# Two heads in the two 64-row halves of TensorE, their maxima placed by DMA, and the split of the maxima on GpSimd

## The chip, the cores and the metric

The kernel runs on the 8 cores of one Trainium2 chip. A core (NeuronCore) has TensorE (PE, the matmul array), VectorE (DVE), ScalarE (ACT), GpSimd (POOL) and SyncE (SP, which here only issues DMAs), an on-chip memory (SBUF) and the banks into which TensorE writes (PSUM). The metric is the device time of the slowest core in microseconds. The batch of 16 is cut over the cores, two batches ("a" and "b", `b` = 0 and 1) on each, and the cores don't talk to each other.

## The reference

A decoder of four blocks on x (16 x 256 x 128), with a context of 1601 rows of 128 for each batch. Cut to what matters:

```python
def _mha(q_in, kv_in, wq, bq, wk, bk, wv, bv, wo, bo):       # 16 heads of 8
    scores = jnp.einsum('bhqd,bhkd->bhqk', Q, K) / math.sqrt(dk)
    probs = jax.nn.softmax(scores, axis=-1)
    attn = jnp.einsum('bhqk,bhkd->bhqd', probs, V)
    return attn.transpose(0, 2, 1, 3).reshape(B, Sq, D) @ wo + bo

# block 0: self-attention (part 0), cross-attention (part 1), relu feed-forward
# block 1: causal self-attention (part 2), cross-attention (part 3), relu feed-forward
# block 2: cross-attention with a key mask (part 4), layer norm
# block 3: linear attention with elu features over the same context, layer norm
x = _L0_xattn_ref(ctx_1024, x, ...)
x = _L1_xattn_ref(x, ctx_1024, ...)
x = _L2_xattn_ref(x, ctx_1024, mask_BxS2_ff1, ...)
x = _L3_xattn_ref(x, ctx_1024, ctx_1024, ...)
```

The work is in the five softmax attentions: parts 0 and 2 with 256 keys, parts 1, 3 and 4 with 1601. The softmax takes the true row maximum away.

## The kernel before

An attention of one part for one batch is a *job*. Its 16 heads go in 8 pairs and 4 *quads* (two pairs). A head has only 8 dimensions. To keep float32 precision in bf16 matmuls, queries and keys are split into three bf16 parts each, and the products of parts that matter are six, so one head takes 6 x 8 = 48 contraction rows (`HEAD_ROWS`). The rows are laid out by a round trip through DRAM: `qstore`/`kstore` write the parts, `qspread`/`kspread` read them back into `qx` and `kx`.

In `kx` a pair of heads lies in rows 0 to 95. In `qx` each head has a column block of its own in which the rows of the other head of the pair are zero. Rows 96 to 98 (`MAX_ROW`) hold the negated row maximum of the query in three bf16 parts, against ones in `kx`; rows 99 to 101 (`MASK_ROW`) hold ones in `qx` against the mask of part 4 in `kx`. So a score comes out of TensorE with its maximum already subtracted, and ScalarE applies only the exponential.

A job has these tasks, each of which names the engine steps in `stages`:

- `mx`, `mxt` (L1073): scores of 128 queries by 512 keys (or 65 at the end) for the two heads of a pair, into two of three `work` banks; VectorE takes the maximum of each bank (L1344, L1338). A long job has 96 banks of 512 in 4 quads, that is 12 `mx` tasks of two banks in a quad.
- `nm` (L1356 to L1371): VectorE joins the partial maxima of a quad and splits them into three bf16 parts, four small instructions of 128 x 8.
- `mt` (L1103): eight small matmuls turn the parts into rows 96 to 98 of two banks; ScalarE copies them into `qx` (L1209, twice).
- `st` (L1004): a *step*, two tiles of 128 keys by the 512 queries of two heads; ScalarE takes the exponential (L1189) of all 128 x 1024 into `probs`, with 6 slots.
- `pv` (L1025): probabilities by values, four heads in the four 32-column strips of the array, summed in `out_bank`; `qc` copies a quad's sums out (L1203).
- then the output product, layer norms (`ln`, `nl`: VectorE and GpSimd) and the feed-forward.

GpSimd splits the long keys (`ksplit`) and issues their `kstore` and `kspread`. `kspread` is 2.4 MB in two DMAs and may start only after the last scores of the job that used this `kx` before.

`make_plan` walks through all tasks once, when the program is built, with the costs of `stages` and a few urgencies, and gives one list, `PLAN`. Each engine then executes its part of the list in order, and semaphores tie the engines together. The list thus sets the order on every queue: a TensorE instruction that waits holds back all behind it. Maxima run a quad ahead of the exponentials (two slots for each kind of job), and the two batches overlap.

At the start, rows 96 to 127 of every `kx` are filled by DMAs on SyncE from a prepared block of `hid` (`clear`, L925: 800 KB each for the long keys), and `qx` is zeroed by VectorE and GpSimd. Before part 4, VectorE zeroes the maxima rows again (L1383).

## Time and profile before

| | us |
|---|---|
| three runs | 796.94, 798.23, 799.23 (median 798.23) |
| the profiled execution: span of its slowest core | 797.5 |
| spans of the 8 cores | 789.4 to 797.5 |
| TensorE busy | 674.8 (85%) |
| VectorE busy | 562.6 (71%) |
| ScalarE busy | 457.2 (57%) |
| GpSimd busy | 132.2 (17%) |

The page gives the profiled execution by its span and no other time of its own. The span runs from the first to the last instruction of a core; the median of the runs is 0.7 us above it. "Busy" is the time in which an engine executes, overlapping instructions counted once. A matmul's row is longer than the time until the next can follow it, since its end is modelled and matmuls overlap; the pace is read from where the next group starts.

### The profile page before, as it was taken

How to read it: one execution, taken by the hardware profiler on the slowest of the kernel's cores; microseconds unless marked ns; L12 is line 12 of the kernel's file. 1: busy time of each engine (PE TensorE's matmuls, PEld its weight loads, DVE VectorE, ACT ScalarE, POOL GpSimd, SP SyncE). 2: the span in 40 equal slices, each digit the busy share in tenths (PEclk: the TensorE clock that was granted, in tenths of full speed). 3: DMA queues.
4: the chain of work that ended last, by engine and by line, in shares of the span. 5: the costliest groups of instructions: out<-in, count | busy, mean ns of one | idle time of the engine just before them, and what ended most of it. 6: DMA issues, size and time to landing. Idle time of an engine off the chain costs nothing.

```text
span 797.5 us, 13987 instructions; the slowest of 8 cores (789.4 to 797.5 us)
## 1 busy us (share of the span) xinstructions
PE 674.8 (85%) x5356; PEld 299.3 (38%) x5356; DVE 562.6 (71%) x1138; ACT 457.2 (57%) x599; POOL 132.2 (17%) x182
## 2 busy tenths in 40 slices
PE   4575657999999999927799989999999899998982
PEld 2333322333354354323354433543335334332321
DVE  4532849888878977216876888868887887889804
ACT  3253420687776666811276747766776576765780
POOL 4423420032013300000000350107000220000000
PEclk8877866899999999976599999999999999999995
DMA  6899760503071600080220150643109120000000
GB/s 154 194 160 194 159 123 0 192 5 124 2 120 46 199 5 2 20 145 0 60 62 1 53 154 1 105 128 101 44 17 154 42 41 1 1 2 7 2 1 7
DMA packets 36103, 56.40 MB, mean 71 GB/s; under 512 B 2248, under 2 KB 29482, under 8 KB 35908
## 3 DMA queue, kind: packets, MB, share of 16 engines
q0 software_dynamic: 5280, 29.69, 18.3%
q1 hardware_dynamic: 30470, 24.89, 12.4%
q10 hardware_dynamic: 288, 0.95, 0.4%
q8 instruction: 42, 0.69, 0.4%
q14 instruction: 23, 0.19, 0.1%
HBM read 33.02 MB, written 20.54 MB: 67 GB/s over the span
## 4 chain that ended last, share of the span: by engine, by line
PE 44%; DVE 13%; ACT 4%; issue 3%; DMA 3%; POOL 0%; DVEq 0%; POOLq 0%; SPq 0%; ACTq 0%
PE out_bank L1025 13%; PE score L1004 12%; PE work L1073 11%; DVE part_max L1344 6%; DMA qx<-q_parts 2%; ACT probs L1189 2%; ACT qx L1209 2%; PE work L1090 1%; PE score L1008 1%; PE work L1137 1%; PE work L1144 1%; PE work L1055 1%; PE work L1103 1%; PE work L1131 1%; PE work L1110 1%
## 5 line engine op out<-in xcount | busy, mean ns | idle before, releaser
L1344 DVE TENSOR_REDUCE part_max<-work 128x1 f32<-128x512 f32 x576 | 367.0, 684 | 91.1 <-PE work L1073 88.2
L1189 ACT ACTIVATE probs<-score 128x1024 f32<-128x1024 f32 (+1 forms) x344 | 338.5, 1022 | 137.7 <-PE score L1004 120.3
L1073 PE MATMUL work<-kx,qx 96*128 96x512 bf16 (+4 forms) x896 | 233.0, 347 | 49.7 <-DMA qx<-q_parts 17.9
L1004 PE MATMUL score<-qx,kx 128*128 128x512 bf16 (+1 forms) x688 | 203.6, 394 | 5.6 <-ACT qx L1209 3.6
L1025 PE MATMUL out_bank<-probs,vx 128*9 128x256 f32 (+1 forms) x2752 | 188.8, 386 | 1.3 <-ACT probs L1189 1.1
L1073 PEld LDWEIGHTS work<-kx,qx 96*128 96x128 bf16 (+1 forms) x896 | 71.4, 101 | 183.0 <-issue 71.1
L1025 PEld LDWEIGHTS out_bank<-probs,vx 128*9 128x9 f32 (+1 forms) x2752 | 60.4, 90 | 101.3 <-issue 59.4
L1004 PEld LDWEIGHTS score<-qx,kx 128*128 128x128 bf16 (+1 forms) x688 | 64.4, 102 | 81.7 <-issue 14.7
L1209 ACT CAST qx<-work 3x512 bf16<-3x512 f32 x80 | 46.3, 578 | 51.1 <-PE work L1103 45.6
L1347 DVE TENSOR_REDUCE neg_max<-work 128x2 f32<-128x512 f32 x64 | 41.1, 686 | 39.2 <-PE work L1073 32.0
L1568 POOL TENSOR_SCALAR var_eps<-mean_var 128x2 f32<-128x2 f32 x16 | 3.6, 223 | 389.9 <-DVE mean_var L1435 389.9
L1103 PE MATMUL work<-ident_bf,max_part 128*3 128x128 bf16 x320 | 29.2, 237 | 14.5 <-DVE max_part L1371 12.2
L1103 PEld LDWEIGHTS work<-ident_bf,max_part 128*3 128x3 bf16 x320 | 20.4, 90 | 32.6 <-issue 20.8
L858 POOL TENSOR_TENSOR k_full<-k_full,k_part 128x400 f32<-128x400 f32 (+1 forms) x24 | 22.7, 945 | 59.1 <-ACT k_part L1257 59.0
L1537 POOL DMA_DIRECT2D kx<-k_parts x12 | 7.8, 656 | 130.0 <-PE score L1004 112.5
L1406 DVE RECIPROCAL recip<-work 128x16 f32<-128x16 f32 x20 | 5.1, 254 | 30.9 <-PE work L1110 30.4
L1203 ACT COPY quad_out<-out_bank 128x256 f32<-128x256 f32 x32 | 11.9, 373 | 22.1 <-PE out_bank L1025 20.1
L860 POOL TENSOR_TENSOR k_part<-k_full,k_part 128x400 bf16<-128x400 f32 (+1 forms) x24 | 22.0, 917 | 0.7
L1338 DVE TENSOR_REDUCE part_max<-work 128x4 f32<-128x260 f32 x48 | 18.3, 423 | 4.0 <-PE work L1073 2.1
L1266 ACT COPY x_t<-work 128x256 f32<-128x256 f32 x8 | 3.0, 374 | 30.7 <-PE work L1131 30.5
L1050 PE MATMUL work<-ctx_n,w_next 128*128 128x400 f32 (+1 forms) x16 | 11.1, 815 | 8.2 <-DMA ctx_n<-in_ctxT_dram 8.2
L1266 ACT COPY yt<-work 128x256 f32<-128x256 f32 x6 | 2.3, 376 | 26.3 <-PE work L1131 26.3
(135 smaller groups left out, 515.1 us busy)
## 6 DMA issues: line engine op xcount, KB each, us to landing
kx<-k_parts POOLq DMA_DIRECT2D x12, 1200.8 KB, 16.1
k_parts<-k_part POOLq DMA_DIRECT2D x6, 1200.8 KB, 7.5
k_parts<-k_part POOLq DMA_DIRECT2D x6, 800.5 KB, 6.6
ctx_n<-in_ctxT_dram SPq DMA_DIRECT2D x5, 800.5 KB, 8.4
qx<-q_parts SPq DMA_DIRECT2D x20, 192.0 KB, 4.0
k_parts<-k_part POOLq DMA_DIRECT2D x6, 400.2 KB, 5.9
q_parts<-q_part SPq DMA_DIRECT2D x10, 192.0 KB, 3.0
...
```

What stands on the lines that cost most here:

```text
L858: ops.tensor_tensor(f, f, part[:, 0, :], ALU.subtract).then_inc(split.sem, 1)
L860: ops.tensor_tensor(part[:, 2, :], f, part[:, 1, :], ALU.subtract).then_inc(split.sem, 1)
L1004: last = nc.tensor.matmul(score[n % 2][0:m, x, :, :], kx[k, j.b][:, pr, 128 * tl:128 * tl + m], qx[j.b][:, 2 * pr:2 * pr + 2, :], start=Tr ...
L1025: last = nc.tensor.matmul(out_bank[HEAD_SUMS * h4:HEAD_SUMS * h4 + VW, :], vx[k, j.b][0:m, tl, 4 * quad + h4, :], probs[0:m, slot, pair if ...
L1073: return nc.tensor.matmul(o_, qx[j.b][0:rows, h, 128 * i:128 * i + 128], kx[k, j.b][0:rows, h // 2, at:at + n], start=True, stop=j.p != CA ...
L1103: last = nc.tensor.matmul(banks[x][MAX_ROW:MAX_ROW + 3, at:at + 128], max_part[:, slot, i, 2 * x + a, :], ident_bf[:], start=True, stop=Tr ...
L1189: nc.scalar.activation(probs[0:m, n % PROB_SLOTS, :, :, :], score[n % 2][0:m], ACT.Exp).then_inc(probs_ready.sem, 1)
L1203: nc.scalar.copy(sums[:, quad, :], out_bank[:]).then_inc(quad_copied.sem, 1)
L1209: nc.scalar.copy(qx[j.b][MAX_ROW:MAX_ROW + 3, h:h + 2, :], work[ring.bank(fill)][MAX_ROW:MAX_ROW + 3, :].rearrange("p (h n) -> p h n", h=2 ...
L1338: nc.vector.tensor_reduce(part_max[:, slot, a::2, :, MCHUNKS], s[:, 0:2 * QT * MTAIL].rearrange("q (p i n) -> q p i n", p=2, i=QT), AX_X, ...
L1344: nc.vector.tensor_reduce(part_max[:, slot, h4, i, c:c + 1], s[:], AX_X, ALU.max).then_inc(free, 1)
L1347: nc.vector.tensor_reduce(neg_max[:, slot, :, h4:h4 + 1], s[:].rearrange("q (i n) -> q i n", i=QT), AX_X, ALU.max, negate=True).then_inc(f ...
```

## The change

Each head of a pair gets a 64-row half of the array. In `kx` and `qx` head `a` now lies in rows 64a to 64a + 47, its mask rows in the three behind (`MASK_ROW` = 48) and its maxima rows in the three behind those (`MAX_ROW` = 51), so 54 rows are used of each half. `qx` has one column block for a pair instead of two. Where one matmul contracted 96 to 128 rows, two matmuls with `tile_position` (0, 0) and (64, 0) contract 48 to 54 rows each and write different banks: an `mx` task is two matmuls of 512 columns as before, an `st` step four of 256 columns instead of two of 512. The causal bias goes into the banks first, in matmuls of 512 columns.

ScalarE no longer writes the maxima into `qx`. `mt` is now two matmuls that turn all twelve rows of a quad (four heads by three parts) into one bank, ScalarE copies them to `max_rows` (12 x 256), and the new task `mp` places them by four DMAs on SyncE. The four splitting instructions of `nm` go to GpSimd; VectorE keeps the joining reduce. `clear` is a VectorE copy over the whole of `kx` (128 x 6404 words for the long keys), ahead of the first `kspread`, instead of a DMA; `qx` is set the same way, and the zeroing before part 4 goes away. Costs in `stages` are changed too, and the plan comes out in another order.

```diff
 def stages(t):
 ...
-        return [("sp", DMA_ISSUE), ("dma", 5.0 if cross else DMA_LATENCY)]
+        return [("dve", 7.0)] if cross else [("dve", 2.4)]
 ...
     if name == "mx":
-        return [("pe", 0.86 if j.p == CAUSAL else 0.43), ("dve", 1.2)]
+        return [("pe", 0.7 if j.p == CAUSAL else 0.26), ("dve", 1.28)]
 ...
+    if name == "mp":
+        return [("sp", 4 * DMA_ISSUE), ("dma", DMA_LATENCY)]
 ...
-        qx = [sb(f"qx{b}", [128, H, SQ], BF16) for b in range(B)]
+        qx = [sb(f"qx{b}", [128, NPAIR, SQ], BF16) for b in range(B)]
 ...
+        max_rows = sb("max_rows", [12, 4, SQ], BF16)
 ...
@@ SyncE @@
-                elif name == "clear":
-
-                    wait_queries_cleared(j.b)
-                    sp.dma_start(kx[k, j.b][MAX_ROW:128, :, :], rest_bf[:, 0:KEYS[k]].unsqueeze(1).to_broadcast([128 - MAX_ROW, NPAIR, KEYS[k]]))\
-                        .then_inc(rest_placed[k][j.b], 16)
 ...
                     for a in range(2):
-                        sp.dma_start(qx[j.b][HEAD_ROWS * a:HEAD_ROWS * a + HEAD_ROWS, a::2, :], by_head(qp_d[k, j.b], a))\
+                        sp.dma_start(qx[j.b][HALF * a:HALF * a + HEAD_ROWS, :, :], by_head(qp_d[k, j.b], a))\
                             .then_inc(q_spread[j.b].sem, 16)
+                elif name == "mp":
+                    quad = task[2]
+                    slot = max_slot((j, quad))
+                    wait_apart(sp, max_turned.sem, max_turned.at((j, quad)))
+                    for h4 in range(4):
+                        at = HALF * (h4 % 2) + MAX_ROW
+                        sp.dma_start(qx[j.b][at:at + 3, 2 * quad + h4 // 2, :], max_rows[3 * h4:3 * h4 + 3, slot, :])\
+                            .then_inc(max_placed[slot].sem, 16)
 ...
@@ TensorE: scores @@
-                        pe.wait_ge(max_placed.sem, max_placed.at((j, pair // 2, 1)))
+                        placed = max_placed[max_slot((j, pair // 2))]
+                        pe.wait_ge(placed.sem, placed.at((j, pair // 2)))
 ...
+                    if j.p == CAUSAL:
+                        for a in range(2):
+                            nc.tensor.matmul(score[n % 2][:, a, :, :], ident_bf[:], causal_k[:], start=True, stop=False)
                     for x, (tl, pr) in enumerate([(TAIL, pair), (TAIL, pair + 1)] if s == "tail" else [(tl, pair) for tl in step_tiles(s)]):
                         m = tile_rows(tl) if k == CROSS else 128
-                        last = nc.tensor.matmul(score[n % 2][0:m, x, :, :], kx[k, j.b][:, pr, 128 * tl:128 * tl + m],
-                                                qx[j.b][:, 2 * pr:2 * pr + 2, :], start=True, stop=j.p != CAUSAL)
-                        if j.p == CAUSAL:
-                            for a in range(2):
-                                last = nc.tensor.matmul(score[n % 2][0:m, x, a, :], ident_bf[:], causal_k[:, tl, :], start=False, stop=a == 1)
+                        for a in range(2):
+                            half = slice(HALF * a, HALF * a + ALL_ROWS)
+                            last = nc.tensor.matmul(score[n % 2][0:m, a, x, :], kx[k, j.b][half, pr, 128 * tl:128 * tl + m], qx[j.b][half, pr, :],
+                                                    start=j.p != CAUSAL, stop=j.p != CAUSAL or x == 1, tile_position=(HALF * a, 0))
 ...
@@ TensorE: maxima @@
+                    def max_scores(o_, pair, a, i, at, n, stop=True):
+                        half = slice(HALF * a, HALF * a + rows)
+                        return nc.tensor.matmul(o_, qx[j.b][half, pair, 128 * i:128 * i + 128], kx[k, j.b][half, pair, at:at + n],
+                                                start=j.p != CAUSAL, stop=stop, tile_position=(HALF * a, 0))
 
                     for a in range(2):
                         ring.wait_free(pe, fills[a])
-                        if name == "mxt":
 ...
-                        elif k == CROSS:
-                            last = max_scores(banks[a][:], 2 * pair + a, i, MCHUNK * c, MCHUNK)
 ...
-                        last.then_inc(full[a], 1)
 ...
+                    elif k == CROSS:
+                        last = [max_scores(banks[a][:], pair, a, i, MCHUNK * c, MCHUNK) for a in range(2)]
 ...
+                    for a in range(2):
+                        last[a].then_inc(full[a], 1)
                 elif name == "mt":
 ...
-                    for x in range(2):
-                        ring.wait_free(pe, fills[x])
-                        for a in range(2):
-                            for i in range(QT):
-                                at = (a * QT + i) * 128
-                                last = nc.tensor.matmul(banks[x][MAX_ROW:MAX_ROW + 3, at:at + 128], max_part[:, slot, i, 2 * x + a, :], ident_bf[:],
-                                                        start=True, stop=True, tile_position=(0, MAX_ROW))
-                        last.then_inc(full[x], 1)
+                    for i in range(QT):
+                        last = nc.tensor.matmul(banks[0][0:12, 128 * i:128 * i + 128], max_part[:, slot, i, :, :].rearrange("p h c -> p (h c)"),
+                                                ident_bf[:], start=True, stop=True)
+                    last.then_inc(full[0], 1)
 ...
@@ ScalarE @@
                 elif name == "mt":
 ...
-                        nc.scalar.copy(qx[j.b][MAX_ROW:MAX_ROW + 3, h:h + 2, :],
-                                       work[ring.bank(fill)][MAX_ROW:MAX_ROW + 3, :].rearrange("p (h n) -> p h n", h=2)).then_inc(max_placed.sem, 1)
 ...
+                        act.wait_ge(max_placed[slot].sem, max_placed[slot].at(old))
+                    nc.scalar.copy(max_rows[:, slot, :], bank[0:12, 0:SQ]).then_inc(max_turned.sem, 1)
 ...
@@ VectorE @@
+                if name == "clear":
+                    set_rows(kx_flat[k, b][:], 0).then_inc(keys_set[k][b], 1)
 ...
-                    if masked(j):
-
-                        wait_last_use(dve, before(j))
-                        nc.vector.memset(qx[b][MAX_ROW:MAX_ROW + 3, :, :].rearrange("p h n -> p (h n)").bitcast(F32), 0.0)\
-                            .then_inc(max_cleared.sem, 1)
 ...
@@ GpSimd @@
+                elif name == "nm":
 ...
+                    if k == CROSS:
+                        pool.wait_ge(max_ready.sem, max_ready.at((j, quad)))
+                    else:
+                        wait_quad_maxima(pool, j, quad)
+                    if old is not None:
+
+                        pool.wait_ge(max_turned.sem, max_turned.at(old))
 ...
+                    nc.gpsimd.tensor_copy(part[0], whole).then_inc(max_split.sem, 1)
 ...
+                    nc.gpsimd.tensor_tensor(rest, whole, part[0], ALU.subtract).then_inc(max_split.sem, 1)
 ...
+                    nc.gpsimd.tensor_copy(part[1], rest).then_inc(max_split.sem, 1)
 ...
+                    nc.gpsimd.tensor_tensor(part[2], rest, part[1], ALU.subtract).then_inc(max_split.sem, 1)
```

The order of TensorE while it works off a quad in steady state (`work<-kx,qx` are maxima, `score` the scores, `out_bank` the values product). Before:

```order
L1073 MATMUL work<-kx,qx 128x512 x2
L1004 MATMUL score<-qx,kx 128x512 x4
L1073 MATMUL work<-kx,qx 128x512 x2
L1025 MATMUL out_bank<-probs,vx 9x256 x8
L1073 MATMUL work<-kx,qx 128x512 x2
L1004 MATMUL score<-qx,kx 128x512 x4
L1073 MATMUL work<-kx,qx 128x65 x8
L1025 MATMUL out_bank<-probs,vx 9x256 x8
L1073 MATMUL work<-kx,qx 128x512 x2
L1004 MATMUL score<-qx,kx 65x512 x2
L1025 MATMUL out_bank<-probs,vx 9x256 x8
L1103 MATMUL work<-ident_bf,max_part 3x128 x8
```

And now:

```order
L1021 MATMUL score<-qx,kx 128x256 x8
L1083 MATMUL work<-kx,qx 128x512 x2
L1039 MATMUL out_bank<-probs,vx 9x256 x8
L1083 MATMUL work<-kx,qx 128x512 x2
L1021 MATMUL score<-qx,kx 128x256 x8
L1039 MATMUL out_bank<-probs,vx 9x256 x8
L1083 MATMUL work<-kx,qx 128x512 x2
L1021 MATMUL score<-qx,kx 128x256 x4
L1111 MATMUL work<-ident_bf,max_part 12x128 x2
L1021 MATMUL score<-qx,kx 128x256 x4
L1083 MATMUL work<-kx,qx 128x512 x2
L1021 MATMUL score<-qx,kx 65x256 x4
```

There are still two `mx` tasks to two steps and one `pv`, and the steps are more often in pairs; a step is four rows of 256 where it was two of 512.

GpSimd around the `kspread` of the last long job (`kx<-k_parts` is the spread, `max_part` the split of the maxima). Before:

```order
L1537 DMA kx<-k_parts 48x8x1601 [waits scores_ready,k_stored1]
L1537 DMA kx<-k_parts 48x8x1601
L1541 DMA kx<-amask_parts 3x8x1601 [waits amask_stored]
L1568 TENSOR_SCALAR var_eps<-mean_var 128x2 [waits post_v]
L1571 TENSOR_TENSOR rstd<-var_eps,half_neg 128x2 [waits post_g]
```

And now:

```order
L1577 CAST max_part<-neg_max 128x8 [waits max_ready,max_turned]
L1579 TENSOR_TENSOR max_rest<-neg_max,max_part 128x8 [waits max_split]
L1582 CAST max_part<-max_rest 128x8 [waits max_split]
L1584 TENSOR_TENSOR max_part<-max_rest,max_part 128x8 [waits max_split]
L1537 DMA kx<-k_parts 48x8x1601 [waits scores_ready,k_stored1]
L1537 DMA kx<-k_parts 48x8x1601
L1542 DMA kx<-amask_parts 3x8x1601 [waits amask_stored]
L1542 DMA kx<-amask_parts 3x8x1601
L1590 TENSOR_SCALAR var_eps<-mean_var 128x2 [waits post_v]
L1593 TENSOR_TENSOR rstd<-var_eps,half_neg 128x2 [waits post_g]
```

The splits of a quad stand directly ahead of the spread, which waits for the last scores of the job before, and the next quad's behind it.

SyncE in part 4 (`q_parts` and `qx<-q_parts` are a job's queries, `ctx_n` the context). Before:

```order
L919 DMA ctx_n<-in_ctx_dram 128x12x128 [waits ctxn_cleared]
L921 DMA ctx_n<-in_ctx_dram 65x128
L829 DMA q_parts<-q_part 128x3x256 [waits q_ready]
L829 DMA q_parts<-q_part 128x2x256 [waits q_split]
L829 DMA q_parts<-q_part 128x256 [waits q_split]
L919 DMA ctx_n<-in_ctx_dram 128x12x128 [waits post_a]
L921 DMA ctx_n<-in_ctx_dram 65x128
L956 DMA qx<-q_parts 48x8x256 [waits scores_ready,q_stored]
L956 DMA qx<-q_parts 48x8x256
```

And now:

```order
L928 DMA ctx_n<-in_ctx_dram 128x12x128 [waits ctxn_cleared]
L930 DMA ctx_n<-in_ctx_dram 65x128
L967 DMA qx<-max_rows 3x256 [waits max_turned]
L967 DMA qx<-max_rows 3x256 x3
L843 DMA q_parts<-q_part 128x3x256 [waits q_ready]
L843 DMA q_parts<-q_part 128x2x256 [waits q_split]
L843 DMA q_parts<-q_part 128x256 [waits q_split]
L959 DMA qx<-q_parts 48x8x256 [waits scores_ready,q_stored]
L959 DMA qx<-q_parts 48x8x256
L928 DMA ctx_n<-in_ctx_dram 128x12x128 [waits post_a]
L930 DMA ctx_n<-in_ctx_dram 65x128
L967 DMA qx<-max_rows 3x256 [waits max_turned]
L967 DMA qx<-max_rows 3x256 x3
```

`qx<-max_rows` is the new task `mp`: four small DMAs that wait for ScalarE's copy, in the one queue with stores, spreads and loads that have waits of their own.

## Rows read from the trace of the kernel before

**Rows 1.** the page: busy time by engine, and the span

```profile
PE 674.8 (85%) x5356; PEld 299.3 (38%) x5356; DVE 562.6 (71%) x1138; ACT 457.2 (57%) x599; POOL 132.2 (17%) x182
span 797.5 us, 13987 instructions; the slowest of 8 cores (789.4 to 797.5 us)
```

**Rows 2.** busy us by stretch: start:end, length, PE, PEld, DVE, ACT, POOL, clock, DMA

```profile
0.00:130.00 130.00, 77.00 (x421) 38.27 (x421) 65.67 (x127) 43.62 (x72) 45.02 (x64) 0.77 0.74 151
130.00:150.00 20.00, 16.52 (x67) 5.27 (x66) 18.18 (x42) 6.35 (x9) 0.95 (x2) 0.61 0.11 27
150.00:320.00 170.00, 165.35 (x1436) 73.82 (x1435) 137.78 (x275) 121.20 (x156) 27.39 (x38) 0.99 0.30 78
340.00:360.00 20.00, 5.54 (x43) 4.49 (x41) 2.96 (x11) 2.40 (x5) 0.94 (x2) 0.67 0.88 143
360.00:400.00 40.00, 30.05 (x105) 12.79 (x107) 30.30 (x69) 8.61 (x17) 1.86 (x4) 0.61 0.11 30
400.00:460.00 60.00, 58.24 (x535) 28.93 (x526) 45.27 (x94) 40.54 (x53) 8.36 (x12) 1.00 0.12 39
460.00:760.00 300.00, 284.33 (x2416) 120.80 (x2417) 249.38 (x481) 201.41 (x245) 43.51 (x53) 0.98 0.24 53
760.00:797.50 37.50, 20.17 (x183) 8.05 (x182) 8.12 (x28) 16.70 (x22) 1.86 (x4) 0.77 0.01 4
```

**Rows 3.** the timeline of a steady stretch: start us, length us, engine, line

```profile
566.13 0.61 PE L1073 MATMUL work<-kx,qx 96*128 96x512 bf16 x2
566.56 2.59 DVE L1344 TENSOR_REDUCE part_max<-work 128x1 f32<-128x512 f32 x4 [0.23 <-PE work L1073]
566.58 1.03 PE L1004 MATMUL score<-qx,kx 128*128 128x512 bf16 x4
567.21 1.94 ACT L1189 ACTIVATE probs<-score 128x1024 f32<-128x1024 f32 x2 [0.88 <-PE score L1004]
567.97 1.05 PE L1025 MATMUL out_bank<-probs,vx 128*9 128x256 f32 x16
568.96 0.61 PE L1073 MATMUL work<-kx,qx 96*128 96x512 bf16 x2
```

**Rows 4.** groups of instructions on VectorE: count, busy us, mean ns

```profile
L1344 DVE TENSOR_REDUCE part_max<-work 128x1 f32<-128x512 f32 x576 | 367.0, 684 | 91.1 <-PE work L1073 88.2
L1383 DVE MEMSET qx<- 3x2048 f32 x2 | 3.5, 1765 | 1.0 <-issue 1.0
```

**Rows 5.** the same for tile max_part alone: PE, PEld, DVE, POOL, clock, DMA

```profile
150.00:320.00 170.00, 6.88 (x88) 5.01 (x88) 8.53 (x44) 0.00 (x0) 0.99 0.30 78
460.00:760.00 300.00, 8.88 (x105) 6.34 (x106) 11.20 (x56) 0.00 (x0) 0.98 0.24 53
```

**Rows 6.** the timeline where the TensorE clock is half

```profile
132.11 4.84 DVE L1344 TENSOR_REDUCE part_max<-work 128x1 f32<-128x512 f32 x8
137.00 0.61 PE L1073 MATMUL work<-kx,qx 96*128 96x512 bf16 x1 [0.20 <-DVE part_max L1344]
```

**Rows 7.** the chain of waits: four instructions of one full-array float32 product

```profile
522.17 0.98 PE work L1137 x4
```

**Rows 8.** groups on ScalarE and GpSimd

```profile
L1209 ACT CAST qx<-work 3x512 bf16<-3x512 f32 x80 | 46.3, 578 | 51.1 <-PE work L1103 45.6 <-ACT k_part L1257 0.4 <-ACT qx L1209 0.4
L1203 ACT COPY quad_out<-out_bank 128x256 f32<-128x256 f32 x32 | 11.9, 373 | 22.1 <-PE out_bank L1025 20.1 <-ACT qx L1209 0.7
L1568 POOL TENSOR_SCALAR var_eps<-mean_var 128x2 f32<-128x2 f32 x16 | 3.6, 223 | 389.9 <-DVE mean_var L1435 389.9
```

**Rows 9.** DMA issues, KB each, us to landing: at 336.5, 93.8 and 339.7 us

```profile
q_parts<-q_part SPq DMA_DIRECT2D x1, 192.0 KB, 2.2
...
q_parts<-q_part SPq DMA_DIRECT2D x1, 192.0 KB, 17.3
...
kx<-k_parts POOLq DMA_DIRECT2D x1, 1200.8 KB, 19.5
qx<-q_parts SPq DMA_DIRECT2D x1, 192.0 KB, 18.3
```

185 lines of the change are left out of this document (93 added, 92 removed).

## The prediction, made before the changed kernel ran

> **What bounds the kernel now.** I read the busy times first, then the same by stretch, then the timeline of one steady stretch. TensorE is busy 85% of a span of 797.5 us, VectorE 71% [rows 1]. By stretch it is plainer [rows 2]: from 150 to 320 and from 400 to 760 us TensorE is busy 165.4 of 170, 58.2 of 60 and 284.3 of 300, at nearly full clock. Outside these 530 us nothing is dense: the start waits for keys and queries, and at 340 to 360 a query spread waits for DMA.
>
> The steady timeline shows how near the next engine is. The pattern repeats from 566.13 to 568.96, in 2.83 us [rows 3]: two `mx` tasks (four matmuls of 512 columns), two steps (four of 512) and one `pv` (16 instructions; the next group starts 0.99 us after it). TensorE's work is 8 x 0.22 + 0.99 = 2.7. VectorE reduces four banks in 2.59 us and waits 0.23; ScalarE takes 1.94 for two exponentials and waits 0.88 [rows 3]. So TensorE sets the pace, and VectorE stands 8% behind it.
>
> **What goes from TensorE.** If the two halves work side by side, a pair of 512-column maxima takes the 0.22 of one. The nearest row for side by side is `pv`: its sixteen instructions, four strips at a time, follow in 0.99 us, while four instructions of a full-array product take 0.98 [rows 3, 7]. That is four to one, so I take two to one for the halves. The scores are four matmuls of 256 columns, each with a weight load. From above they cost what two of 512 cost, 0.43; from below half, 0.22. The period then needs 0.99 + 0.43 + 2 x (0.22 to 0.43) = 1.9 to 2.3 us, either way under VectorE's 2.59, and under the 2.42 that four reduces take at the 0.605 each (8 in 4.84) of the place where VectorE is the bound [rows 6]. I take 0.3 for a step; the end hardly depends on it.
>
> The trace shows loads beside matmuls, since a load's busy time is within the matmuls' in every dense stretch [rows 2]. The Trainium skill (TensorE: Matmul & The Clock Gate, LDWEIGHTS) has a load take its columns over 1.2 GHz, whatever its rows: about 107 ns, an estimate from that page. Four in a row would be 0.43 a step and eat the scores' gain, which is the upper end above; the time forecast would stay.
>
> **What that is worth.** The pace passes to VectorE, so I count VectorE's work by stretch.
>
> - 150 to 320: 137.8 busy, of which 8.5 are the 44 splitting instructions that leave it [rows 2, 5]. Left 129.3.
> - 460 to 760: 249.4 busy, less 11.2 for 56 such instructions and 3.5 for the two clears of part 4 [rows 2, 4, 5]. Left 234.7.
>
> A reduce occupies VectorE 0.64 on the mean (367.0 over 576 [rows 4]) and 0.605 where one follows the other [rows 6]. All 576 at that pace would be 18 less; I take a third, 2 and 4 of it in these two stretches: 127.3 and 230.7.
>
> How full can VectorE be? Now it is at 0.83 in the second stretch. Where it is the bound already, it runs eight reduces with no gap, so nearly 1; I call it 0.99. TensorE's order is fixed, it will still be some 87% busy, and a quad change or a new job costs a gap, so I take the middle, 0.91: 139.9 and 253.5 us, savings of 30.1 and 46.5. At 0.83 they would be 17 and 22, at 0.99 41 and 67.
>
> From 400 to 460 the causal job makes TensorE the fuller engine: 58.2 against 45.3 [rows 2]. Its bias matmuls stay as many columns as before, its maxima and scores halve. TensorE needs some 47 after, VectorE some 42, so I take 50: 10 saved, from 5 to 14.
>
> **What it adds.** Four things on the path, one beside it.
>
> - *Placement.* Before: two copies of 0.578 and TensorE's eight small turns. Now one copy (128 x 256 takes 0.373 [rows 8]), four issues on SyncE at about 0.4, and a landing. A small store lands in 2.2 us when the queues are quiet [rows 9]. Against the two copies that is 0.37 + 1.6 + 2.2 - 1.16 = 3.0 us more. On GpSimd the four splits are 8 elements wide; the nearest row there is 0.223 for 2 [rows 8], against 0.20 on VectorE (11.2 over 56 [rows 5]), so 0.1 more for a quad, 3.1 in all. In the dense stretches the maxima are a quad ahead, and a quad's exponentials (13 steps, 12.6 us at 0.97 [rows 3]) fit in VectorE's quad of some 17 with 3.1 to spare, so this costs nothing there. It costs where nothing else can run: once in the closing of the last job, 3.1, and in each of the four short jobs, whose chain is only partly covered by the other batch, 2 each: 11.
> - *Both banks at once.* `mx` now waits for two free banks ahead of its first matmul. Of three banks, the second comes free while VectorE starts its last full one. TensorE begins 0.20 us after a release, and at half clock a 512-column matmul takes 0.61 until its bank can be read [rows 6]: 0.81 against a reduce of 0.61, so 0.20 lost for each pair. At full clock the first bank is read 0.43 after the matmul's start (566.13 to 566.56 [rows 3]), 0.63 in all, and next to nothing is lost. Half clock rules 130 to 150 and 360 to 400, with some 28 pairs: 5.6.
> - *The clears on VectorE.* A memset of 2048 elements takes 1.765 [rows 4], so 6404 words take 5.5 at that pace, and up to 11 if a copy runs at half of it; twice, with about 4 for the short tiles. They fall before 40 us, where VectorE has half of its time free (65.7 busy of 130 [rows 2]): 0, up to 8. The 1.6 MB of fill that leave the DMA queues can give back a few us: 0 to -8. I set 0 for both.
> - *Splits beside long work on GpSimd.* A split may stand behind a key split or a spread's wait. GpSimd is 17% busy, and the order puts the splits ahead of the spread: 0.
>
> Sum, on the profiled execution: 797.5 - 30.1 - 46.5 - 10 + 11 + 5.6 = 727.5. The median of the runs lies 0.7 above its span: 728. The profiled execution and the runs agree to that much, so nothing is scaled.
>
> **The rivals.**
>
> *A, slower: the small placements wait behind the big spreads.* Each of six long jobs has a 2.4 MB spread, started by the last scores of the job before, just as a quad's maxima are due (the orders shown). The rows speak for it: a 192 KB store that lands in 2.2 us when quiet took 17.3 when issued 2.3 us behind a spread, and a query spread 18.3 [rows 9]. TensorE meets that wait at the first step of the quad, and all maxima behind it stand too. At 17.3 less the spare 3.1, some 14 for each of the six: 728 + 84 = 812. It makes the kernel slower from 12 us each. Against it: those transfers were large themselves and shared the queues, a placement is 1.5 KB.
> The measured store shows the wait, not who is served first. The Trainium skill (DMA: Bandwidth & Descriptors, Queues, rings and completion order) says an engine takes turns between the queues, a packet of some ten descriptors at a time. By that rule a placement waits for one packet of the spread, an estimated 3 to 6 us, and is hidden in the spare 3.1 but for a few; no run so far shows a transfer this small in a spread.
>
> *B, it doesn't do what it says: the halves don't run side by side.* Then TensorE has the same columns, more loads and fewer turns. Only the turns' rows get lighter: 6.9 and 8.9 us of TensorE in the two stretches, three quarters off [rows 5], about 10 with the causal one. With 16.6 added: 797.5 - 10 + 16.6 + 0.7 = 805. Against it stands `pv`.
>
> *C, faster still: VectorE gets to its limit.* At 0.99: 797.5 - 41 - 67 - 14 + 16.6 + 0.7 = 693. For it: the period has slack for TensorE and ScalarE. Against it: one order, three banks and 13 steps to be woven in.
>
> *D, the clock falls.* The granted clock was 0.98 to 1.00 (2.4 GHz) in the dense stretches; where VectorE set the pace and TensorE had only maxima between waits, from 130 to 150, it was 0.61, much of it at the lower level of 1.2 GHz [rows 2]. After the change VectorE sets the pace everywhere. At half clock the period would be some 3.9, so if a third of the 470 us is affected: 728 + 157 x 0.5 = 806. Against it: between the waits TensorE here also has steps and values products, and in the dense stretches it waits for VectorE now and again and kept its clock.
>
> **How the numbers follow.** The forecast gets 0.60, A 0.13, B 0.06, C 0.16, D 0.05. A change of 0.3%, 2.4 us, is about what a measurement can tell from none. Faster is the forecast, C and a part of B and A that comes out mild, with the forecast's own tail the other way: 0.82. Within 0.3%: 0.03. Slower: 0.15. The forecast's own range is 705 to 765, from VectorE's filling of 0.95 to 0.85 and the added terms. To leave out no more than 2 in 10 it is opened towards C and towards A and B: 695 to 798.
>
> **What would show it.** In the changed profile: TensorE's share falls to 70 to 78%, VectorE's rises to 72 to 75% and its row of tenths reads 9 in most slices from 150 us on. In steady state four reduces repeat every 2.4 to 2.7 us, and VectorE's idle time is no longer ended by TensorE. The second matmul of a pair starts within some tens of ns of the first. TensorE's longest waits are for VectorE's reduces, and waits for `qx<-max_rows` are short, 3 to 4 us from issue to landing. The clock stays near 1 in the dense stretches. I am wrong if TensorE waits for the placements by 10 us at a time (A), if pairs of matmuls follow at 0.22 (B), or if VectorE still idles 15% between 460 and 700 with neither.

## The result: 858 us, 7.5% slower, and the profile after

| | before | after |
|---|---|---|
| median of the runs, us | 798.2 | 857.6 (856.4 to 859.2) |
| ratio, with its 95% interval | | 1.075 (1.073 to 1.078) |
| span of the profiled execution's slowest core | 797.5 | 857.4 |
| TensorE, VectorE, ScalarE, GpSimd busy, us | 675, 563, 457, 132 | 602, 531, 419, 172 |
| granted clock, mean of the slowest core | 0.906 | 0.789 |

The forecast was 728, its range 695 to 798. Every engine but GpSimd did less, and the whole took 59 us more. The page of the profile after, which answers to [rows 1], with its row of the granted clock in tenths:

```profile
span 857.4 us, 15244 instructions; the slowest of 8 cores (846.5 to 857.4 us)
PE 602.1 (70%) x5740; PEld 255.5 (30%) x5740; DVE 531.4 (62%) x982; ACT 419.0 (49%) x559; POOL 172.1 (20%) x343
PEclk8667555598979959965569987799698789797786
```

VectorE is nobody's bound at 62%. The same by stretch, as in [rows 2]: a sparse stretch, and the two dense ones. The first answers to 150 to 320 us of before. The second holds the causal job too, so it answers to 400 to 760 (two of the rows in [rows 2]).

```profile
86.00:168.00 82.00, 41.36 (x230) 15.19 (x228) 50.73 (x88) 17.64 (x28) 18.01 (x25) 0.50 0.44 96
165.00:320.00 155.00, 122.58 (x1276) 49.73 (x1274) 108.95 (x200) 94.58 (x125) 33.97 (x70) 0.86 0.31 73
444.00:845.00 401.00, 317.36 (x3378) 134.20 (x3374) 271.13 (x496) 239.09 (x297) 69.18 (x143) 0.87 0.21 45
```

TensorE is now busy 79% of both and VectorE 70% and 68%. Before, VectorE was at 81% and 82% there, with TensorE at 97% and 95%. No engine is full, and the clock is 0.86 and 0.87 where it was 0.98 to 1.00. So the gaps have to be read. The loss is spread over the whole: the six big key spreads (the last four are released by the last scores of the job before) start 4, 5, 12, 25, 34 and 48 us later than before, and the end is 60 later. Three kinds of gap stand out. First the waits of TensorE and VectorE (waiting instruction, what it waited for, us in all, times, the longest):

```profile
DVE part_max L1364 <- PE work L1083: 137.7, 172, 19.8
PEld score L1021 <- DMA qx<-max_rows: 44.5, 9, 10.5
PE score L1021 <- DMA qx<-max_rows: 40.5, 7, 9.8
```

VectorE waits 138 us for the long jobs' maxima, where it waited 88 [rows 4]. TensorE waits at the first step of a quad for the placement, in seven of the 40 quads. Two placements show what sets that wait, one without other transfers and one beside a spread (SyncE's issues, GpSimd's spread, and TensorE's first step behind them):

```profile
817.88 2.70 SPq L967 DMA_DIRECT2D qx<-max_rows  x4
822.27 0.61 PE L1021 MATMUL score<-qx,kx 54*128 54x256 bf16 x8 [2.62 <-DMA qx<-max_rows]
...
234.57 2.70 SPq L967 DMA_DIRECT2D qx<-max_rows  x4
235.70 1.29 POOL L1537 DMA_DIRECT2D kx<-k_parts  x2 [3.05 <-PE score L1021]
249.64 0.61 PE L1021 MATMUL score<-qx,kx 54*128 54x256 bf16 x4 [8.91 <-DMA qx<-max_rows]
```

From the first issue to the step it is 4.4 us in the quiet and 15.1 beside a spread. The Trainium skill (DMA: Bandwidth & Descriptors, Queues, rings and completion order) has the queues take turns by packets; the estimate worked out from it before the run, 3 to 6 us, does not hold in that case. The measurement decides: the step begins 12.4 us after the last of the four placements was issued (at 237.27), with nothing else than the 2.4 MB spread beside them. Four of the seven waits are long, 8.1, 9.8, 8.9 and 8.7 us. Each ends 14 to 22 us after the issue of a spread, and they make up 35.5 of the 40.5 us.

Then the steady state, which answers to [rows 3] (start us, length us, engine, line; weight loads left out):

```profile
715.99 0.39 PE L1083 MATMUL work<-kx,qx 51*128 51x512 bf16 x2
...
716.21 0.39 PE L1021 MATMUL score<-qx,kx 54*128 54x256 bf16 x4
716.41 2.54 DVE L1364 TENSOR_REDUCE part_max<-work 128x1 f32<-128x512 f32 x4 [0.47 <-PE work L1083]
...
717.25 0.39 PE L1083 MATMUL work<-kx,qx 51*128 51x512 bf16 x2 [0.65 <-DVE part_max L1364]
...
717.47 0.40 PE L1021 MATMUL score<-qx,kx 54*128 54x256 bf16 x4
...
717.79 1.05 PE L1039 MATMUL out_bank<-probs,vx 128*9 128x256 f32 x16
...
718.78 0.39 PE L1083 MATMUL work<-kx,qx 51*128 51x512 bf16 x2
```

The halves work side by side: two matmuls of 512 columns are followed by the step after 0.22 us, and the step of four times 256 is followed after 0.32 at most. That is what the forecast took. But VectorE waits 0.47 ahead of its four reduces, since the pair stood behind a values product, and the second pair waits 0.65 for VectorE. The same work as in [rows 3] repeats after 2.79 us (715.99 to 718.78), where it was 2.83 and 2.4 to 2.7 were expected.

Last the end of a quad (the four placements are issued, and what TensorE does until the next steps are under way):

```profile
728.78 2.70 SPq L967 DMA_DIRECT2D qx<-max_rows  x4
729.12 0.39 PE L1083 MATMUL work<-kx,qx 51*128 51x512 bf16 x2 [0.83 <-DVE part_max L1364]
730.37 0.39 PE L1083 MATMUL work<-kx,qx 51*128 51x512 bf16 x2 [0.85 <-DVE part_max L1364]
731.62 0.61 PE L1083 MATMUL work<-kx,qx 51*128 51x512 bf16 x2 [0.86 <-DVE part_max L1364]
733.08 0.61 PE L1083 MATMUL work<-kx,qx 51*128 51x512 bf16 x2 [0.85 <-DVE part_max L1364]
734.54 0.61 PE L1083 MATMUL work<-kx,qx 51*128 51x512 bf16 x2 [0.85 <-DVE part_max L1364]
734.92 1.09 PE L1021 MATMUL score<-qx,kx 54*128 54x256 bf16 x8
738.42 1.89 PE L1039 MATMUL out_bank<-probs,vx 128*9 128x256 f32 x16
```

and the granted clock (the column behind the five engines) ahead of it and in it:

```profile
725.00:729.00 4.00, 3.30 (x50) 1.17 (x42) 3.65 (x7) 2.46 (x4) 0.81 (x4) 1.00 0.00 0
729.00:733.50 4.50, 1.81 (x8) 0.51 (x8) 3.79 (x6) 0.18 (x1) 0.00 (x0) 0.73 0.01 3
733.50:740.00 6.50, 5.41 (x40) 1.92 (x38) 5.18 (x9) 3.88 (x4) 0.00 (x0) 0.50 0.00 0
```

While this placement is under way TensorE has maxima alone, one pair in 1.3 us. The clock then falls to 0.50 (1.2 GHz), and the steps and the values product behind run there (1.89 us instead of 1.05). So there were four suspects: the placement, the wait for both banks, the clock, and the order that the new costs gave the plan.

### The profile page after: what moved, and what is told of

Read it like the earlier page. It is cut to its first block, busy times and chain, and to the rows that moved or that the text cites. A ratio compares the mean times of both kernels' runs of the same rounds, so it can differ in the third digit from the quotient of the medians.

```text
span 857.4 us, 15244 instructions; the slowest of 8 cores (846.5 to 857.4 us)
## 1 busy us (share of the span) xinstructions
PE 602.1 (70%) x5740; PEld 255.5 (30%) x5740; DVE 531.4 (62%) x982; ACT 419.0 (49%) x559; POOL 172.1 (20%) x343
## 4 chain that ended last, share of the span: by engine, by line
PE 47%; DVE 22%; DMA 14%; issue 8%; ACT 7%; SPq 2%; ACTq 0%; POOL 0%; POOLq 0%; DVEq 0%
PE out_bank L1039 16%; DVE part_max L1364 14%; PE work L1083 12%; PE score L1021 7%; DMA qx<-max_rows 5%; DMA q_parts<-q_part 5%; ACT probs L1197 4%; PE work L1069 2%; DMA ctx_n<-in_ctxT_dram 2%; PE work L1064 2%; PE work L1090 1%; DVE neg_max L1367 1%; PE work L1145 1%; PE work L1152 1%; SPq L967 1%
## 5 line engine op out<-in xcount | busy, mean ns | idle before, releaser
L1364 DVE TENSOR_REDUCE part_max<-work 128x1 f32<-128x512 f32 x576 | 368.7, 684 | 139.7 <-PE work L1083 137.7
L1083 PE MATMUL work<-kx,qx 48*128 48x512 bf16 (+4 forms) x896 | 157.8, 383 | 131.1 <-DVE part_max L1364 91.2
L1039 PE MATMUL out_bank<-probs,vx 128*9 128x256 f32 (+1 forms) x2752 | 202.1, 412 | 7.9 <-ACT probs L1197 6.4
L1021 PE MATMUL score<-qx,kx 54*128 54x256 bf16 (+1 forms) x1376 | 139.6, 305 | 48.1 <-DMA qx<-max_rows 40.5
L1083 PEld LDWEIGHTS work<-kx,qx 48*128 48x128 bf16 (+1 forms) x896 | 42.5, 97 | 259.5 <-issue 144.6
L1021 PEld LDWEIGHTS score<-qx,kx 54*128 54x128 bf16 (+1 forms) x1376 | 66.3, 104 | 111.1 <-DMA qx<-max_rows 44.5
L1577 POOL CAST max_part<-neg_max 128x8 bf16<-128x8 f32 x40 | 8.0, 200 | 353.5 <-DVE neg_max L1374 282.7
L1219 ACT CAST max_rows<-work 12x256 bf16<-12x256 f32 x40 | 14.2, 354 | 47.2 <-PE work L1111 46.9
L872 POOL TENSOR_TENSOR k_full<-k_full,k_part 128x400 f32<-128x400 f32 (+1 forms) x24 | 26.8, 1118 | 18.4 <-ACT k_part L1266 18.2
L1378 DVE TENSOR_TENSOR q_full<-q_full,q_part 128x256 f32<-128x256 f32 x10 | 7.2, 721 | 22.1 <-ACT q_part L1245 22.1
L877 POOL CAST k_part<-k_full 128x400 bf16<-128x400 f32 (+1 forms) x32 | 19.5, 623 | 1.2 <-POOL k_full L872 0.9
L1090 PE MATMUL work<-causal_q,ident_bf 128*128 128x512 bf16 x32 | 12.2, 471 | 8.0 <-DVE neg_max L1367 4.6
```

The source lines that it names most:

```text
L872: ops.tensor_tensor(f, f, part[:, 0, :], ALU.subtract).then_inc(split.sem, 1)
L877: ops.tensor_copy(part[:, int(label[4]), :], f).then_inc(split.sem, 1)
L1021: last = nc.tensor.matmul(score[n % 2][0:m, a, x, :], kx[k, j.b][half, pr, 128 * tl:128 * tl + m], qx[j.b][half, pr, :], start=j.p != CAUS ...
L1039: last = nc.tensor.matmul(out_bank[HEAD_SUMS * h4:HEAD_SUMS * h4 + VW, :], vx[k, j.b][0:m, tl, 4 * quad + h4, :], probs[0:m, slot, a, pair ...
L1083: return nc.tensor.matmul(o_, qx[j.b][half, pair, 128 * i:128 * i + 128], kx[k, j.b][half, pair, at:at + n], start=j.p != CAUSAL, stop=sto ...
L1090: nc.tensor.matmul(banks[a][:], ident_bf[:], causal_q[:].rearrange("p i n -> p (i n)"), start=True, stop=False)
```

## The experiments

Medians; the kernel before took 797.7 to 801.1 beside them.

| run | what it is | us | ratio to before (95%) |
|---|---|---|---|
| e1 | changed kernel, no placement | 824.0 | 1.032 (1.026 to 1.038) |
| e2 | e1, placement at no cost in the plan | 828.4 | 1.034 (1.031 to 1.038) |
| e3 | changed, fillers in maxima alone | 847.8 | 1.060 (1.055 to 1.064) |
| e4 | changed, bank by bank | 837.5 | 1.046 (1.043 to 1.049) |
| e5 | e1, e3 and e4 together | 798.8 | 1.001 (0.999 to 1.004) |
| e11 | e5, four fillers for two | 802.5 | 1.005 (1.003 to 1.008) |
| e6 | changed, steps held to an even pace | 869.6 | 1.088 (1.084 to 1.091) |
| e7 | changed, splits on VectorE | 874.6 | 1.094 (1.091 to 1.096) |
| e8 | changed, reduces of 256 columns | 821.5 | 1.027 (1.024 to 1.030) |
| e12 | before, lighter matmuls | 761.8 | 0.952 (0.948 to 0.955) |
| e13 | before, both banks at once | 820.0 | 1.026 (1.023 to 1.028) |
| e14 | halves, old order, no placement, bank by bank | 766.8 | 0.959 (0.954 to 0.965) |
| e15 | e14 with the placement by DMA | 939.6 | 1.174 (1.169 to 1.180) |
| e17 | e15 with both banks at once | 964.0 | 1.203 (1.196 to 1.210) |
| e10 | ScalarE places, bank by bank, fillers, new order | 814.4 | 1.017 (1.013 to 1.022) |
| e16 | ScalarE places, bank by bank, old order | 792.4 | 0.990 (0.987 to 0.993) |
| e18 | e16 with the splits on VectorE | 790.1 | 0.990 (0.986 to 0.994) |
| e19 | e16 with fillers | 793.9 | 0.996 (0.993 to 0.999) |

### The placement, taken out

```diff
-                        pe.wait_ge(placed.sem, placed.at((j, pair // 2)))
+                        pe.wait_ge(max_turned.sem, max_turned.at((j, pair // 2)))
...
-                        sp.dma_start(qx[j.b][at:at + 3, 2 * quad + h4 // 2, :], max_rows[...])   # x4
```

ScalarE's wait for the placement before goes too.

> The changed kernel in the same order, without the four placing DMAs of a quad: the maxima rows of qx keep their first values, and a quad's first step waits only for ScalarE's copy of the turned maxima. Time so far 857.6, before 798. If the placements' waits are the main cost (the 44.5 us in which TensorE waited for qx<-max_rows, and the SyncE queue they stand in), it falls by 35 to 50, to about 815. If the order and the clock are the main cost, the waits go but the same stretches of maxima alone stand in the order, and it falls by 10 to 25 only, to about 840.

It fell by 34, to 824, just short of the 35 to 50: the placements' waits are real and more than half of what was lost. By the starts of the spreads, 29 of it come in the three stretches that hold the long waits at 73, 250 and 552 us. In the next run the plan was also told that a placement costs nothing (`mp`: `[("sp", 0.0)]`).

> As the run without placements, and the plan is made with a placement at no cost, so that the first step of a quad follows the turn closely and fewer maxima stand alone. If the latency of a placement, in waits and in the order it forces, is the main cost, the kernel is now faster than before: 760 to 785. If both banks at once and the clock of TensorE cost the rest by themselves, it stays at 800 or above.

828, no better than e1 and far from the 760 to 785 of the first case, with the plan's other new costs in place. So freeing the plan of the latency does not by itself bring the gain.

### The clock

```diff
+ if task in fill_after:          # 67 places
+     pe.wait_ge(probs_ready.sem, probs_ready.at(all_steps[n - 2]))
+     for _ in range(2):
+         nc.tensor.matmul(score[n % 2][:, 0, :, :], ident_bf[:], causal_q[:], start=True, stop=True)
```

> The changed kernel in the same order, with two more matmuls of 512 columns (identity by the causal bias, into the score bank that is free) after every maxima task of a long job that follows another with no step or values product between: 67 places, work that has no use but to keep TensorE active. If the clock that falls after maxima alone is the main cost (some 130 us of the dense part ran at 1.2 GHz), the clock rises from 0.79 to 0.85 or more and the time falls by 15 to 35, to about 830. If the placement or the order is the cost, the time stays within 5 of 858 or grows.

848: 10 us for a clock that rose from 0.79 to 0.83 (the slowest core; 0.83 to 0.85 over the eight). That is less than the 15 to 35 expected. It is a lower bound of what the clock costs, since the fillers take TensorE's time themselves (134 matmuls).

### Both banks at once

```diff
-                    for a in range(2):
-                        ring.wait_free(pe, fills[a])
+                    # in words: wait for bank 0, matmul of head 0, wait for bank 1, matmul of head 1
```

This is for the `mx` tasks of long jobs alone.

> The changed kernel in the same order, with one edit: of a long job's maxima task, the first matmul waits for its own bank alone, and the second for its own after it. If waiting for both banks at once is a main cost (VectorE waited 137.7 us for maxima), the time falls by 15 to 25, to about 838. If it costs only at half clock, some 5 us. If it is nothing, or if it costs the halves their being side by side, the time is the same or up to 10 more.

837, 20 less. The same edit the other way round in the kernel before, whose maxima went bank by bank (here in all maxima tasks, the short jobs' and the tails' too):

> The kernel before with one edit: a maxima task waits for both of its banks ahead of its first matmul. If that wait is costly in itself, as the 20 us that the bank-by-bank run gave back suggest, 10 to 20 slower: 810 to 818. If it only costs where VectorE sets the pace, within 6 of 798.

820, 21 more, at the clock of before (0.90 to 0.92). VectorE's wait for maxima grew by about the same against the 88.2 of [rows 4]:

```profile
DVE part_max L1345 <- PE work L1073: 107.8, 151, 11.5
```

Two kernels, at two clocks, give the same price, so it is the wait itself. In a third, e17 against e15 below, it is 24.

### The three together

> The changed kernel with three edits at once: no placement (824 alone, against 858), a long job's maxima task waiting bank by bank (837 alone) and the fillers after maxima alone (848 alone). If the three are separate costs, their gains add up: 858 - 34 - 20 - 10 = 794. If they are one cost seen three times (an uneven order that starves VectorE and lets the clock fall), the sum is less, 805 to 815. Either way it leaves open where the gain of the halves went if it stays near 795.

799: the sum of the single gains gave 794, so they are nearly separate. But that is only the time before. With four fillers in each place:

> The changed kernel with the three edits of e5 (no placement, bank by bank, fillers), with four filler matmuls in each of the 67 places instead of two. If the clock is what is left between 799 and the forecast, the clock rises over 0.87 and the time falls by 5 to 15, to about 789. If two already held what can be held, or if the fillers now stand in the way of the next maxima at half clock, it stays within 4 of 799 or grows.

The clock rose to 0.89 to 0.91, near that of before (0.91 to 0.92), and the time did not fall (802.5). Two dense stretches of e11 (clock 0.98 in both):

```profile
165.00:305.00 140.00, 122.23 (x1289) 49.57 (x1286) 106.21 (x196) 91.97 (x122) 32.31 (x71) 0.98 0.32 71
430.00:765.00 335.00, 295.46 (x3118) 122.91 (x3132) 256.77 (x468) 213.25 (x269) 65.43 (x127) 0.98 0.26 51
```

VectorE is busy 76% and 77% of them. So at nearly the old clock, without placements and without the two-bank wait, VectorE is still not filled. This alone does not clear the clock, since 268 fillers stand in TensorE's queue. But e14 below, 32 faster at a lower clock, shows that something else is left.

### Is VectorE the bound at all?

> The changed kernel in the same order, with the four splitting instructions of a quad back on VectorE. If VectorE were the bound, as forecast, its 32 us more would cost 15 to 30: 873 to 888. If VectorE has idle time everywhere (it is busy 62%), it costs 0 to 8, or gains a few where GpSimd held a split back.

874.6, 17 more for four instructions a quad. Taken alone this falls to the case in which VectorE is the bound. But the four also stand in the chain from a quad's last reduce to its placement, so a second run was needed that lightens VectorE without touching that chain:

```diff
- tensor_reduce(part_max[:, slot, h4, i, c:c + 1], s[:], AX_X, ALU.max)
+ tensor_reduce(part_max[:, slot, h4, i, c:c + 1], s[:, 0:256], AX_X, ALU.max)
```

> The changed kernel in the same order, with each of the 576 reduces of long jobs reading 256 of its 512 columns, so that the maximum is taken over half of the keys. A reduce then takes some 0.35 instead of 0.61. If VectorE were the bound, 576 x 0.26 = 150 us of its work go and the time falls by 80 or more, below 780. If TensorE at half clock and the waits between the engines set the pace, it falls by 20 to 50, to about 820.

```profile
L1364 DVE TENSOR_REDUCE part_max<-work 128x1 f32<-128x256 f32 x576 | 217.3, 419 | 229.9 <-PE work L1083 228.4
```

The reduces are 151 us lighter (217.3 against 368.7 in the changed kernel) and the time falls by 36. VectorE's waits grew by 91 instead. So it is not the bound. That it matters by its latency, in the chain bank, reduce, next pair, is how I read these waits and those of e7; no run separates it.

### An even pace

```diff
+ if ahead < 18 and other is not None and other <= time + 2.0:
+     continue            # this step is held back, the maxima go first
```

> The changed kernel with one more rule in the planner: a step of a long job is held back while the maxima are less than 18 tasks ahead of the steps and the next maxima task could go instead. The exponentials then spread over the whole of a quad instead of running faster than the maxima and then leaving them alone. If the stretches of maxima alone are what lowers the clock and starves VectorE in the stretch behind, the half-clock time in the dense stretches falls by half and the time by 15 to 40, to about 830. If the cost is in the placements' own waits or in both banks at once, it stays within 8 of 858.

A miss: 870, 12 more, with as much of the span at half clock. Holding steps back made TensorE wait at other places. That an order is better can't be had by this rule.

### Lighter matmuls in the old order

```diff
-                            last = max_scores(banks[a][:], 2 * pair + a, i, MCHUNK * c, MCHUNK)
+                            last = max_scores(banks[a][:, 0:MCHUNK // 2], 2 * pair + a, i, MCHUNK * c, MCHUNK // 2)
...
+                        heads = 1 if k == CROSS else 2
+                        last = nc.tensor.matmul(score[n % 2][0:m, x, 0:heads, :], kx[k, j.b][:, pr, 128 * tl:128 * tl + m],
+                                                qx[j.b][:, 2 * pr:2 * pr + heads, :], start=True, stop=j.p != CAUSAL)
```

> The kernel before in its own order, where in the long jobs every maxima matmul writes 256 columns instead of 512 and every score matmul the 256 queries of one head instead of two; VectorE reads the 256 columns twice and ScalarE one head's scores twice, so their work keeps its size. This leaves out half of the scores, and gives TensorE what the halves give it, with nothing else of the change: no placement, no wait for two banks, no new order. If the forecast's first step holds (TensorE is the bound, and lighter matmuls hand the pace to VectorE at 0.91 of its time, with the splits still on it), the time falls by 35 to 50, to about 755. If the lighter TensorE loses its clock, the granted clock falls from 0.91 to 0.80 to 0.85 and the time stays between 785 and 810.

762, 37 less than before, with a clock of 0.87 to 0.89. Its two dense stretches:

```profile
150.00:310.00 160.00, 140.99 (x1443) 71.60 (x1448) 134.45 (x275) 122.10 (x160) 27.05 (x38) 0.98 0.34 84
440.00:720.00 280.00, 243.09 (x2449) 122.53 (x2453) 244.47 (x481) 201.55 (x249) 47.02 (x58) 0.95 0.26 58
```

TensorE is busy 88% and 87% of them and VectorE 84% and 87%, against 81% and 83% before. VectorE comes level with TensorE, as forecast, if the order is the old one; it is not filled to 0.91. That made the order the open question.

### The halves in the old order

The plan was made by the old `stages` and rules, word for word. Then only the new tasks were put in:

```diff
+ for t in rest:
+     out.append(t)
+     if t[0] == "mt":
+         out.append(("mp",) + t[1:])
+     ...                     # the clears behind load_x and the first query split
```

> The halves in the order of the kernel before: its plan word for word, with the new tasks put in (a placement's place behind each turn, the clears early on VectorE). Maxima wait bank by bank, and no DMA places them. What is left of the change are the halves, the splits on GpSimd, one bank for the turns and the clears. If the order that the new costs made is what ate the gain of the lighter matmuls (762 in the order before, 799 in the new one with the same two edits and fillers), the time is 755 to 775. If the halves themselves cost what is missing, it stays at 790 or above.

767, against 799 for e5, which has the same two edits and the fillers besides. The order is the only other thing in which they differ. So the order of the changed kernel costs 32 us even where no placement has to be hidden, and more if the fillers help e5 as they helped the changed kernel (e5 without them was not run). e14 has the lower clock of the two (0.85 against 0.86 to 0.87). Where the 32 are lost is seen by the spreads, each of which waits for the last scores of the job before; the third and the sixth in e5, then in e14:

```profile
219.18 1.29 POOL L1553 DMA_DIRECT2D kx<-k_parts  x2 [3.19 <-PE score L1028]
600.95 1.30 POOL L1553 DMA_DIRECT2D kx<-k_parts  x2 [4.41 <-PE score L1028]
204.79 1.29 POOL L1559 DMA_DIRECT2D kx<-k_parts  x2 [0.43 <-issue]
569.05 1.30 POOL L1559 DMA_DIRECT2D kx<-k_parts  x2 [0.44 <-issue]
```

e5 is 14 us behind at the third, 32 at the sixth and 35 at the end of the profiled execution. In e14 the forecast's steady state is there to be seen, for a while:

```profile
639.32 10.57 DVE L1386 TENSOR_REDUCE part_max<-work 128x1 f32<-128x512 f32 x17
640.76 0.39 PE L1102 MATMUL work<-kx,qx 51*128 51x512 bf16 x2
640.99 0.60 PE L1040 MATMUL score<-qx,kx 54*128 54x256 bf16 x8
641.42 0.89 PE L1102 MATMUL work<-kx,qx 51*128 51x512 bf16 x2
642.25 1.05 PE L1058 MATMUL out_bank<-probs,vx 128*9 128x256 f32 x16
643.23 0.39 PE L1102 MATMUL work<-kx,qx 51*128 51x512 bf16 x2
```

Seventeen reduces without a gap, and a period of 2.47 us (640.76 to 643.23) where it was 2.83. It does not last: over the whole second dense stretch VectorE is busy 78%, TensorE 89%.

```profile
425.00:740.00 315.00, 280.29 (x2998) 120.68 (x2995) 244.36 (x456) 215.81 (x264) 64.18 (x122) 0.93 0.28 55
```

> The same with the four placing DMAs of each quad, which the order before leaves no room for: a quad's first step stands some two maxima behind its turn, so TensorE waits nearly the whole latency of about 5 us in each of 40 quads. If the placement costs what it did in the new order (34), it comes to about 795; if the close order makes TensorE wait each time and its clock falls too, to 830 or more.

940: in the order before, the placement costs 173 us, 4.3 for each of 40 quads on the mean (with the clock down to 0.77 besides). The waits come to about as much, and they are of two kinds (the sum of all, then a quiet one and two behind a spread):

```profile
PE score L1045 <- DMA qx<-max_rows: 182.0, 30, 18.4
692.10 0.61 PE L1045 MATMUL score<-qx,kx 54*128 54x256 bf16 x4 [3.43 <-DMA qx<-max_rows]
590.52 1.29 POOL L1567 DMA_DIRECT2D kx<-k_parts  x2 [0.43 <-issue]
608.84 0.61 PE L1045 MATMUL score<-qx,kx 54*128 54x256 bf16 x4 [17.46 <-DMA qx<-max_rows]
728.99 0.61 PE L1045 MATMUL score<-qx,kx 54*128 54x256 bf16 x4 [18.44 <-DMA qx<-max_rows]
```

Five waits, of 14.6 to 18.4 us, end 18 to 23 us after the issue of a spread and make 85.5 of the 182; the others are 0.7 to 8 us, with a median of 3.5. Five at 17 come to what rival A had priced, six at 14.

> The changed kernel with the order of before and nothing else: both banks awaited at once and the maxima placed by DMA. By the sum of single costs it would be the run without placement plus 20 for the banks and the placement's price in that order. If the new plan was a help that hid the placement, it is slower than 858; if the new plan cost more than it hid, 820 to 850.

964, 24 more for the two-bank wait. So the new order was a help to the changed kernel as it stands (858): it buys back 106 of these us by putting maxima alone into the placement's latency, and it gives up some 32 of what the halves bring. I take the two as belonging together, so that the placement's price is both; e2, planned with a free placement and no faster, speaks against it, so it is not shown.

### Versions that compute all of the reference

ScalarE's copies can write the maxima if the maxima rows come first in each half:

```diff
-MASK_ROW = HEAD_ROWS
-MAX_ROW = MASK_ROW + 3
+MAX_ROW = 0
+HEAD0 = 3
+MASK_ROW = HEAD0 + HEAD_ROWS
...
+ for a in range(2):      # ScalarE, instead of the copy to max_rows and the DMAs
+     nc.scalar.copy(qx[j.b][HALF * a:HALF * a + 3, 2 * quad:2 * quad + 2, :], bank[HALF * a:HALF * a + 3, :])
```

> A version that computes all of the reference: the halves, with the maxima rows first in each half (rows 0 to 2 and 64 to 66), so that ScalarE writes them from one bank by two copies and no DMA places them; VectorE clears them before each job; maxima bank by bank, with the fillers, and a new plan with these costs. Against e5 (799, no placement at all) it adds 0.9 us of ScalarE a quad and two clears a job. If the placement cost what its DMAs wait, it comes to 795 to 810; if any placing costs, to 815 or more.

814 in a new order with new costs, between the two cases expected.

> A version that computes all of the reference, in the order before: the halves, maxima rows first in each half and written by ScalarE, cleared by VectorE before each job, maxima bank by bank, splits on GpSimd. Against the run without placement it adds a second copy a quad and two clears a job, some 10 to 15. If the order was the cause it is faster than the kernel before, 765 to 785; if not, 800 or above.

792.4 in the old one, 0.7 to 1.3% faster than before. This was above the 765 to 785 expected. Against e14 it is 26 more: the second copy stands in the chain of each quad, a turn is eight small matmuls again instead of two, and the clears are 14.6 us of VectorE, ahead of each job's first maxima. How the 26 divide was not tried. Two variants:

> The full version in the order before (e16, 792) with the four splitting instructions of a quad back on VectorE. In the new order that cost 17, since VectorE had 32 us more. In the old order a quad's maxima are awaited at once, and the split takes some 0.35 us less from its reduce to its last part on VectorE than on GpSimd, 14 in 40 quads. If VectorE's time is what counts, 800 to 810; if the latency is, 780 to 792.

790.1, the same within the intervals. Here the splits' engine makes no difference, while in the new order it made 17.

> The full version in the order before (e16, 792) with the filler matmuls after maxima that stand alone, of which this order has far fewer. If the clock (0.84 against 0.91) still costs there, 2 to 8 faster; if not, within 3 of 792.

793.9, no gain: the old order leaves few maxima alone (19 places for fillers instead of 67), and the clock did not move.

## Why the prediction was wrong, step by step

- **The halves side by side, and the cost of a step.** Right: 0.22 for a pair of 512 columns and 0.32 at most for a step, loads included, where 0.3 was taken.
- **TensorE's lighter work hands the pace to VectorE at 0.91.** The direction was right, shown by e12 (762; the expectation before it put this step alone, with the splits left on VectorE, at 755) and by the 2.47 us period in a part of e14. Its size was off: VectorE came to 0.84 and 0.87 in e12, to 0.78 in e14's second stretch, and to 0.70 and 0.68 in the changed kernel. The step reads "TensorE's order is fixed" and then goes on as if it were still the old order. The order had been shown to change, and how much a denser or sparser order is worth was not in the sum: it is 32 us (e14 against e5).
- **The placement, 11.** This is the term that failed most plainly. It measured 34 in the changed kernel's order (e1), and 173 in the old one (e15). "This costs nothing there", of the dense stretches, rested on 3.1 us to spare (a quad of 17 less 12.6 of exponentials would leave 4.4). Two things were wrong in it. The latency was put at 3.0 us more than before whatever else the queues do; behind a spread TensorE stood still for 8.1 to 9.8 us in the changed kernel (35.5 us in four places, two of them in the dense stretches) and for 14.6 to 18.4 in e15. And the spare time was ScalarE's, while TensorE's queue is in order: at the end of a quad TensorE can only do what the plan has put there. The old plan has the next steps there, which wait some 3.5 us each in e15 even with quiet queues; the new plan has maxima alone, which hide the latency and run the clock down.
- **Both banks at once, 5.6.** Mis-sized: 20 (e4) and 21 (e13). The step argued that at full clock nothing is lost, from maxima alone. In the dense stretches each pair stands between steps and values products, and a pair that starts one reduce later holds all of these back. e13 loses its 21 at the clock of before.
- **The splits on GpSimd, 19.7 off VectorE in the two dense stretches.** The size fits in the changed kernel, 17 for the whole (e7), but by luck: it was put there because VectorE would be the bound, which it is not (e8). Nothing in the old order (e18).
- **The clears, 0.** Right: 7.64 us for both long ones (5.5 each estimated), ahead of 28 us:

```profile
19.73 7.64 DVE L1321 COPY kx<-two_ones 128x6404 f32<-128x6404 f32 x2
```

  and with them on VectorE the first quad of e14 ends within 2 us of that of before (46 and 45 us). In the changed kernel it ends at 60, and in e5, of the same order without placements, too.
- **Rival A, the placements behind the spreads (0.13).** It happened: waits of 8 to 10 us at four places (by 73, 110, 250 and 552 us of the trace), where it was put at 14 for each of six. (The first two spreads have no job before them; the waits at 73 and 110 come behind these.) These four are 35.5 of the 40.5 us of waits for placements, and most of what e1 gave back came in the stretches that hold them. So rival A is about half of the 59 us against before, and the smaller part of the 130 us against the forecast.
- **Rival D, the clock (0.05).** It happened too: 0.86 and 0.87 in the dense stretches against 0.98 to 1.00. It was priced at 78, for a third of the time at half clock. What the runs bound is less: fillers gave 10 (e3) and nothing more (e11), their own work counted in, and e14 is 32 faster than e5 at a lower clock. What the clock costs by itself is not shown.
- **Rivals B and C.** B did not happen, as the rows of the steady state show. C did not either; e14's seventeen reduces in a row show that VectorE can be filled for a time where nothing else interferes.

The account, each with its run: the halves with a single bank's wait, splits on GpSimd and no placement, in the old order, 799 to 767. The new order adds 32 (e5, 799, with fillers). Putting back the placement (34), both banks (20) and taking out the fillers (10) adds 64 by single runs and 59 together: 858. What in the new costs makes the order worse was not tried beyond e2 and e6, and stays open. Even e14, which places no maxima at all, is 39 short of the forecast.

The chances were wrong as well. Three costs of one kind (the placement, the spread ahead of it, the second bank), each a latency in an in-order queue, were each argued down to near nothing, and only the spread got a rival. The new order, in which all of them meet, got none.
